# Scan inputs as three one-pass products of rounded halves, and eight scan steps without pair additions

## The chip, the cores and the metric

The kernel runs on one core of one Trainium2 chip. The metric is device time in microseconds (us) of one launch; three runs of the kernel before took 379.06, 379.07 and 379.25 us, median 379.07 us. One more execution was profiled. The five engines named below are TensorE (PE in the profile, with PEld for its weight loads), VectorE (DVE), ScalarE (ACT), GpSimd (POOL) and SyncE (SP, which only starts transfers here).

## The reference, cut to what matters

The program is a chain of six layers on an activation of 2 x 64 tokens and 1024 features: a quantised product with a context, a selective state-space layer, a base product with low-rank experts, an attention over the context, a grouped-query attention and a permuted MLP. Only the second layer is touched. Its core, for 2048 channels d and 16 states n, is a recurrence over the 64 tokens:

```python
delta = jax.nn.softplus(dt @ Wdt.T + dt_bias)

def step(state, xs):
    d_t, B_t, C_t, u_t = xs
    dA = jnp.exp(d_t[..., None] * A)
    state = dA * state + (d_t * u_t)[..., None] * B_t[:, None, :]
    y_t = jnp.einsum('bdn,bn->bd', state, C_t)
    return (state, y_t)
...
y = jnp.swapaxes(ys, 0, 1) + u * D_param
y = y * jax.nn.silu(gate)
return y @ W_out.T
```

The term `(d_t * u_t) * B_t` is called the scan input here, `d_t * u_t` is du.

## The kernel before, in words

Five engines run five programs written out by hand; semaphores alone order them, and each engine takes its instructions in the order of its program. A weight unit of 1 MB comes from HBM into one of seven ring slots as soon as the slot's last reader has signalled.

**The scan loop.** The 2048 channels are 16 blocks of 128 partitions, the 16 states are two halves of 8 (HN), so there are 32 steps (STEPS); step s is block s // 2 and half s % 2. A step's tile has 128 partitions (channels) and 1024 columns: 2 batches x 8 states x 64 tokens. A step goes through four engines:

- ScalarE, `decay(s)` (line 770): 8 exponentials make dA for the step. It runs up to three steps ahead of the scan.
- TensorE, `scan_input(s)` (lines 1086 to 1105): for each batch one float32 product of du (64 tokens on the rows of the array x 128 channels, line 1103) with `bdiag`, a diagonal spread of B (64 tokens x 512 columns). Batch 0 uses rows 0 to 63 of the array and batch 1 rows 64 to 127. The trace shows a float32 product as two records. The result is in two PSUM banks.
- VectorE, `scan(s)` (line 1611): one scan instruction over the 1024 columns, which reads dA and PSUM, and writes `state[s % 4]`.
- GpSimd (line 620): the state is multiplied by C. Then (line 623) it adds states 6 and 7 to states 4 and 5, the pair addition, so that 6 sums are left of 8. In the steps of `DVE_TIMES_C` (5, 11, 18, 24) VectorE makes the product with C instead (`times_c`, line 1617), and GpSimd only the pair addition.
- TensorE, `state_sum(s)` (line 1147): the 6 remaining states are summed in PSUM by products with the identity, 128 columns each. It stands three steps later in TensorE's order: step s of its loop (lines 1151 to 1162) is `scan_input(s)`, what else is due, one product of the gate projection (`gate_products(1)`, line 1027) in 16 of the steps, and `state_sum(s - 3)`.

What else is due in the loop: the transposes of du for the next 4 blocks (`turn_du`, line 936, at steps 4, 10, 16; ScalarE copies them out of PSUM bank 5 in `du_copy`, line 728), the delta of later blocks (`time_steps`, line 1056, at steps 2 and 6, and `softplus_out`, line 1589), the transposes of the gate (`turn`, at steps 8, 13, 19, 30), and on VectorE `gate_y` (lines 1624 and 1628) after steps 12, 20 and 28, the silu of the gate (line 1549). `scan_input(s)` waits for `scan(s - 2)`, whose banks it takes; `scan(s)` waits for `state_sum(s - 4)`, whose state tile it takes.

**After the loop.** TensorE goes from `state_sum(29)` straight into the output projection (`output`, line 1171, between the last sums), then through `split_products` (lines 979 and 986), where weights are split into a rounded high part (ScalarE, `high`, line 797) and the rest (VectorE, `low`, line 1654), both in the type float32r. `rounded` and `plain` are two names of one piece of SBUF, 8192 columns: the scan loop keeps bdiag, du and `state[0]` there, and the first split units take it afterwards. That is why ScalarE waits for `reduced` (line 829) ahead of `high(1)`.

**Ahead of the loop.** VectorE normalises B and C (line 1579), makes `bdiag` (line 1584), and after it waits for ScalarE's logarithm (line 1589); GpSimd spreads C (`cdiag`, line 596) once `bdiag` is there.

Of the kernel before, what the change touches and what calls it, by code (L numbers as in the profile page):

```python
# [12 lines left out]
ALU = mybir.AluOpType  # L13
ACT = mybir.ActivationFunctionType
AX = mybir.AxisListType.X
F32 = mybir.dt.float32
# [5 lines left out]
P = 128  # L22
B, L = 2, 64
# [3 lines left out]
UN = 512  # L27
# [5 lines left out]
DI = 2048  # L33
# [10 lines left out]
STEPS = 2 * DT  # L44
SUMS = 6
DIRECT = 1
DVE_TIMES_C = (5, 11, 18, 24)
STATES = 4


# [38 lines left out]
def perceiver(nc, dram, out):  # L89
# [7 lines left out]
    with ExitStack() as stack:  # L97
# [3 lines left out]
        def sem(name):  # L101
            return stack.enter_context(nc.semaphore(name))
# [18 lines left out]
        def carve(tile, start, *dims):  # L121
            size = 1
            for d in dims:
                size *= d
            ap = tile[:, start:start + size]
            if len(dims) == 2:
                ap = ap.rearrange("p (a b) -> p a b", a=dims[0])
            if len(dims) == 3:
                ap = ap.rearrange("p (a b c) -> p a b c", a=dims[0], b=dims[1])
            return ap  # L130
# [60 lines left out]
        sg = carve(arena, 6240, DT, P)  # L191
        cwide = carve(arena, 8288, NS * P)
        dA = carve(arena, 10336, 3, HN * P)
        state = [plain[:, 3 * HN * P:4 * HN * P]] + [carve(arena, 13408 + HN * P * i, HN * P) for i in range(STATES - 1)]
        cdiag = carve(arena, 23296, NS, L)
        ident2 = carve(arena, 24320, L)
        proj = carve(arena, 16480, 3, UN)
# [5 lines left out]
        rms_junk = carve(arena, 22976, R)  # L203
        dtT = carve(arena, 23040, P)
        half_ones = carve(arena, 23168, P)
        bdiag = plain[:, 0:NS * L].rearrange("p (n t) -> p n t", n=NS)
        du = plain[:, NS * L:NS * L + DI]
        sg_high = carve(arena_r, 4192 - UN, DT, P)
        sg_low = carve(arena_r, 6240, DT, P)

# [111 lines left out]
        delta_ready = sem("delta_ready")  # L322
        du_ready = sem("du_ready")
        duT_psum = sem("duT_psum")
        du_copied = sem("du_copied")
        bdiag_ready = sem("bdiag_ready")
        cdiag_ready = sem("cdiag_ready")
# [170 lines left out]
        def input_bank(s, b):  # L498
            return 2 * (s % 2) + b

        def rows_of(b):
            return slice(L * b, L * b + L)

        def wide(ap, count):

            n = ap.shape[1]
            return ap.rearrange("p (u n) -> p u n", u=1).to_broadcast([P, count, n])
# [39 lines left out]
        def _(pool):  # L547
# [57 lines left out]
            def states(s):  # L605
                return state[s % STATES].rearrange("p (b q) -> p b q", b=B)

            products = 0
            for s in range(STEPS - DIRECT):

                if s in DVE_TIMES_C:
                    pool.wait_ge(dve_prod, DVE_TIMES_C.index(s) + 1)
                else:
                    pool.wait_ge(scan_done, s + 1)
                    if s < 2:
                        pool.wait_ge(c_rest, 3)
                        pool.wait_ge(c_ready, 1)
                    c = cwide[:, HN * P * (s % 2):HN * P * (s % 2) + HN * P]
                    products += 1
                    pool.tensor_tensor(state[s % STATES], state[s % STATES], c, ALU.mult).then_inc(prod_ready, 1)  # L620
                    pool.wait_ge(prod_ready, products)
                v = states(s)
                pool.tensor_tensor(v[:, :, L * 4:L * 6], v[:, :, L * 4:L * 6], v[:, :, L * 6:L * 8],  # L623
                                   ALU.add).then_inc(pairs_ready, 1)
                if s == 1:
                    time_by_u(1)
                if s in Z_AT:
                    time_by_u(2 + Z_AT.index(s))
# [20 lines left out]
        def _(act):  # L649
# [75 lines left out]
            def du_copy(g):  # L725

                act.wait_ge(duT_psum, g + 1)
                act.activation(du[:, UN * g:UN * g + UN], psum[:, 5, :], ACT.Copy).then_inc(du_copied, 1)

            def c_copy(c):  # L730
                act.wait_ge(c_psum, 2)
# [57 lines left out]
            def high(m):  # L789

                arrived(act, split_units[m])
                if m >= 3:
                    act.wait_ge(*split_done[m - 3])
                if m % 3 == 2 and split_units[m - 3] < spare[0] < split_units[m]:

                    act.wait_ge(*last_use[spare[-1]])
                act.activation(unit_halves[m % 3][:, 0, :, :], slot(split_units[m]), ACT.Copy).then_inc(unit_high, 1)  # L797
# [23 lines left out]
                    act.dma_start(bk, dram["bk"].to_broadcast([P, D])).then_inc(bias_in, 16)  # L821


            high(0)
            act.wait_ge(gated, NB)
            act.dma_start(permi, dram["perm_row"].to_broadcast([P, D])).then_inc(perm_in, 16)
            act.dma_start(perm_coli, dram["perm_col"]).then_inc(perm_in, 16)
            act.wait_ge(dbu_ready, STEPS)
            act.wait_ge(reduced, STEPS - STATES + 1)
            high(1)  # L830
            gated_high(3)
            for m in range(2, 7):
# [98 lines left out]
        def _(pe):  # L931
# [70 lines left out]
            def turn(j):  # L1002

                pe.wait_ge(proj_sb, j + 1)
                if j >= 2 and j < NG:
                    pe.wait_ge(projT_read, j - 1)
                if j == NG:
                    pe.wait_ge(delta_ready, 4)
                if j > NG:

                    pe.wait_ge(du_copied, min(j - NG + 2, NG))
                if j == NB - 1:
                    pe.wait_ge(gated, NB - 1)
                transpose4(turn_bank(j), proj[:, j % 3, :], 0, projT_psum)
# [33 lines left out]
            def time_steps(g):  # L1048

                if g == 0:  # L1050
                    pe.wait_ge(const_ready, 5)
                    pe.wait_ge(dtT_ready, 1)
                if g >= 2:
                    pe.wait_ge(du_copied, g - 1)
                for k in range(GD * g, GD * g + GD):
                    last = pe.matmul(psum[:, z_bank(g), P * (k % GD):P * (k % GD) + P], wdtT[0:R + 1, P * k:P * k + P],
                                     dtT[0:R + 1, :], start=True, stop=True)
                last.then_inc(z_psum, 1)
# [27 lines left out]
            def scan_input(s):  # L1086

                if s % (2 * GD) == 0:
                    pe.wait_ge(du_copied, s // (2 * GD) + 1)
                if s == 0:  # L1090
                    pe.wait_ge(bdiag_ready, 1)
                    pe.wait_ge(c_rest, 2)
                if s == 1:
                    pe.wait_ge(c_rest, 3)
                    pe.wait_ge(c_ready, 1)
                if s >= 2:
                    pe.wait_ge(scan_done, s - 1)

                k = s // 2
                left = slice(P * k, P * k + P)  # L1100
                right = slice(HN * (s % 2), HN * (s % 2) + HN)
                for b in range(B):
                    last = pe.matmul(psum[:, input_bank(s, b), :], du[rows_of(b), left], bdiag[rows_of(b), right, :], start=True,  # L1103
                                     stop=True)
                last.then_inc(dbu_ready, 1)

            for j in range(NG):
# [25 lines left out]
            def state_sum(s):  # L1133

                paired = s < STEPS - DIRECT
                pe.wait_ge(*((pairs_ready, s + 1) if paired else (dve_prod, len(DVE_TIMES_C) + s - STEPS + DIRECT + 1)))
                k = s // 2
                g = k // GD
                if s % (2 * GD) == 0 and g < 2:
                    pe.wait_ge(delta_ready, g + 1)  # L1140
                if g >= 2:
                    pe.wait_ge(yg_ready, g - 1)
                cols = slice(P * (k % GD), P * (k % GD) + P)
                v = state[s % STATES].rearrange("p (b n t) -> p n b t", b=B, n=HN)
                count = SUMS if paired else HN
                for n in range(count):
                    last = pe.matmul(psum[:, 6 + g % 2, cols], ident[:, :], v[:, n, :, :],  # L1147
                                     start=(s % 2 == 0 and n == 0), stop=(s % 2 == 1 and n == count - 1))
                last.then_inc(reduced, 1)
# [258 lines left out]
        def _(dve):  # L1408
# [172 lines left out]

            dve.wait_ge(ssm_normed, 3)
            dve.wait_ge(const_ready, 6)
            dve.tensor_tensor(bdiag, wide(ident2, NS), along(ssm[:, R:R + NS], L), ALU.mult).then_inc(bdiag_ready, 1)

            def softplus_out(g):
                dve.wait_ge(softlog, g + 1)
# [4 lines left out]
            def c_rest_copy(c):  # L1592
# [4 lines left out]
            dve.wait_ge(delta_ready, 1)  # L1597
            dve.tensor_tensor(zbuf[:, 0, :].rearrange("p (k t) -> p k t", k=GD), delta[:, 0:GD, :], uc[:, 0:GD, :],
                              ALU.mult).then_inc(du_ready, 1)
            c_rest_copy(0)  # L1600
            c_rest_copy(1)
            c_rest_copy(2)

            def scan(s):
# [32 lines left out]
            for s in range(STEPS):  # L1637
                scan(s)
                if s in DVE_TIMES_C or s >= STEPS - DIRECT:
                    times_c(s)  # L1640
                if s == 1:
                    softplus_out(1)
                if s in Z_AT:
                    softplus_out(2 + Z_AT.index(s))
                if s in GATE_AT:
                    silu(NG + GATE_AT.index(s))
                if s >= 12 and (s - 12) % 8 == 0:
                    gate_y((s - 12) // 8)
# [16 lines left out]
                    last.then_inc(unit_low, 1)  # L1665

            gated_low(GATE_HALF)
            low(0)
            gate_y(NG - 1)
            low(1)  # L1670
# [291 lines left out]
```

## Time and profile before

| | |
|---|---|
| median of three runs | 379.07 us |
| the profiled execution | 379.14 us |
| its span, first to last instruction | 377.2 us |
| TensorE clock granted | 1.00 (2.4 GHz) on average over the span |
| busy: PE, DVE, ACT, POOL | 345.2, 270.6, 199.3, 121.4 us |
| the scan loop, first scan to end of the last product with C | 86.8 to 191.6 us of the span |

Times of rows are us from the start of the span. 1.94 us of the profiled execution lie around the span. In a timeline row the first number is the start and the second the time that the merged instructions took; brackets hold the engine's idle time before them and what ended it. In the chain of work that ended last, each piece begins where the one before it ended. The end of a matmul is modelled, and it lies some tenths of a microsecond behind the start of the next.

### The profile page before, as it was taken

How to read it: one execution, taken by the hardware profiler on the slowest of the kernel's cores; microseconds unless marked ns; L12 is line 12 of the kernel's file. 1: busy time of each engine (PE TensorE's matmuls, PEld its weight loads, DVE VectorE, ACT ScalarE, POOL GpSimd, SP SyncE). 2: the span in 40 equal slices, each digit the busy share in tenths (PEclk: the TensorE clock that was granted, in tenths of full speed). 3: DMA queues.
4: the chain of work that ended last, by engine and by line, in shares of the span. 5: the costliest groups of instructions: out<-in, count | busy, mean ns of one | idle time of the engine just before them, and what ended most of it. 6: DMA issues, size and time to landing. Idle time of an engine off the chain costs nothing.

```text
span 377.2 us, 5167 instructions
## 1 busy us (share of the span) xinstructions
PE 345.2 (92%) x1984; PEld 222.7 (59%) x1984; DVE 270.6 (72%) x355; ACT 199.3 (53%) x397; POOL 121.4 (32%) x96
## 2 busy tenths in 40 slices
PE   0688999999899989999999989899999999899996
PEld 0334444653566656666664877678343477787795
DVE  2776167757887999998967599896820798975381
ACT  1981234179999778597612564563012459251350
POOL 2600000025999889798930011012000020310000
PEclk9999999999999999999999999999999999999999
DMA  6999999563003011156037879699999996000001
GB/s 245 425 420 417 334 422 417 223 223 111 2 1 114 0 36 76 17 225 258 27 115 255 334 301 422 206 349 347 377 423 372 419 420 278 2 2 2 0 2 57
DMA packets 12967, 81.86 MB, mean 217 GB/s; under 512 B 2109, under 2 KB 2365, under 8 KB 3661
## 3 DMA queue, kind: packets, MB, share of 16 engines
q1 hardware_dynamic: 11614, 78.23, 53.2%
q10 hardware_dynamic: 1296, 3.22, 2.3%
q8 instruction: 16, 0.26, 0.3%
q14 instruction: 9, 0.07, 0.1%
q0 software_dynamic: 32, 0.07, 0.0%
HBM read 80.86 MB, written 0.52 MB: 216 GB/s over the span
## 4 chain that ended last, share of the span: by engine, by line
PE 61%; DVE 17%; POOL 9%; DMA 6%; ACT 3%; issue 2%; SPq 0%; DVEq 0%; POOLq 0%; ACTq 0%
PE psum L1027 13%; PE psum L979 8%; PE psum L1249 7%; PE psum L1147 7%; DMA ring<-in_ctx 6%; PE psum L1103 6%; POOL arena L620 4%; PE psum L986 4%; PE psum L1171 4%; PE psum L936 3%; DVE rounded L1654 3%; DVE arena L1611 2%; PE psum L1368 2%; PE psum L1403 2%; POOL plain L620 2%
## 5 line engine op out<-in xcount | busy, mean ns | idle before, releaser
L770 ACT ACTIVATE arena<-arena 128x126 f32<-128x126 f32 x256 | 76.5, 388 | 9.8 <-DVE arena L1611 9.2
L1027 PE MATMUL psum<-ring,hT 128*128 128x512 f32 x128 | 60.6, 602 | 0.8 <-ACT hT L686 0.8
L1611 DVE TENSOR_TENSOR_SCAN arena<-arena,psum 128x1024 f32<-128x1024 f32 x24 | 54.2, 2273 | 3.3 <-PE psum L1103 3.0
L560 POOL TENSOR_TENSOR small<-small 128x1 f32<-128x1 f32 x6 | 9.3, 1543 | 134.6 <-DVE small L1452 129.0
L620 POOL TENSOR_TENSOR arena<-arena 128x1024 f32<-128x1024 f32 x20 | 47.2, 2362 | 5.4 <-DVE arena L1611 5.4
L1654 DVE TENSOR_TENSOR rounded<-ring,rounded 128x2048 fp32r<-128x2048 f32 x16 | 36.5, 2286 | 17.0 <-ACT rounded L797 17.0
L1147 PEld LDWEIGHTS psum<-arena,ident 128*128 128x128 f32 x292 | 35.6, 192 | 12.9 <-issue 10.0
L797 ACT ACTIVATE rounded<-ring 128x2048 fp32r<-128x2048 f32 x16 | 30.6, 1913 | 19.5 <-PE psum L986 11.6
L1027 PEld LDWEIGHTS psum<-ring,hT 128*128 128x128 f32 x128 | 22.2, 190 | 27.1 <-issue 26.0
L1147 PE MATMUL psum<-arena,ident 128*128 128x128 f32 x292 | 37.3, 278 | 0.9 <-POOL arena L623 0.9
L1103 PE MATMUL psum<-plain 64*128 64x512 f32 x128 | 36.1, 641 | 1.7 <-DVE arena L1611 1.4
L979 PE MATMUL psum<-rounded,split 128*128 128x512 f32 x96 | 24.7, 399 | 2.5 <-DVE rounded L1654 1.9
L1249 PE MATMUL psum<-ring,arena 128*64 128x512 f32 x96 | 24.4, 593 | 0.0
L936 PEld LDWEIGHTS psum<-ident,arena 128*128 128x128 f32 x120 | 13.4, 140 | 14.5 <-issue 7.3
L979 PEld LDWEIGHTS psum<-rounded,split 128*128 128x128 f32 x96 | 17.5, 188 | 7.5 <-DVE rounded L1654 3.0
L936 PE MATMUL psum<-ident,arena 128*128 128x128 f32 x120 | 18.8, 280 | 3.3 <-DVE arena L1589 1.0
L623 POOL TENSOR_TENSOR arena<-arena 128x256 f32<-128x256 f32 x23 | 21.1, 920 | 1.6
L936 PE MATMUL psum<-ident,h 128*128 128x128 f32 x48 | 7.4, 304 | 15.1 <-DVE h L1463 11.8
L1611 DVE TENSOR_TENSOR_SCAN plain<-arena,psum 128x1024 f32<-128x1024 f32 x8 | 18.2, 2273 | 4.1 <-PE psum L1103 4.1
L675 ACT ACTIVATE arena<-ring,small 128x2048 uint8<-128x2048 f32 (+1 forms) x9 | 16.9, 1899 | 8.0 <-DMA ring<-in_ctx 8.0
L620 POOL TENSOR_TENSOR plain<-plain,arena 128x1024 f32<-128x1024 f32 x7 | 17.0, 2428 | 10.0 <-DVE plain L1611 10.0
L797 ACT ACTIVATE arena_halves<-ring 128x2048 fp32r<-128x2048 f32 x8 | 15.3, 1916 | 6.1 <-PE psum L986 5.6
(217 smaller groups left out, 577.8 us busy)
## 6 DMA issues: line engine op xcount, KB each, us to landing
ring<-in_w_in SPq DMA_DIRECT2D x16, 1024.0 KB, 14.5
ring<-in_ctx SPq DMA_DIRECT2D x13, 1024.0 KB, 11.3
ring<-in_w_out SPq DMA_DIRECT2D x8, 1024.0 KB, 4.8
ring<-in_ctx_t SPq DMA_DIRECT2D x7, 1024.0 KB, 5.1
ring<-in_w_base SPq DMA_DIRECT2D x4, 1024.0 KB, 4.8
ring<-in_x_wk SPq DMA_DIRECT2D x4, 1024.0 KB, 10.1
ring<-in_a_wo SPq DMA_DIRECT2D x4, 1024.0 KB, 10.9
ring<-in_x_wq SPq DMA_DIRECT2D x3, 1024.0 KB, 8.9
```

Of the source, the lines that this page charges most:

```text
L620: pool.tensor_tensor(state[s % STATES], state[s % STATES], c, ALU.mult).then_inc(prod_ready, 1)
L623: pool.tensor_tensor(v[:, :, L * 4:L * 6], v[:, :, L * 4:L * 6], v[:, :, L * 6:L * 8], ALU.add).then_inc(pairs_ready, 1)
L770: last = act.activation(to, of, ACT.Exp, scale=a_par[:, k, state_no:state_no + 1])
L797: act.activation(unit_halves[m % 3][:, 0, :, :], slot(split_units[m]), ACT.Copy).then_inc(unit_high, 1)
L936: last = pe.transpose(psum[:, bank, P * k:P * k + P], tile[:, c:c + P], ident[:, :])
L979: pe.matmul(psum[:, bank, :], left(0, k0 + k), unit[:, w, k, :], start=(start and k == 0 and w == 0), stop=False)
L1027: last = pe.matmul(psum[:, proj_bank(j), :], hT[:, k, :], slot(w_in + u)[:, k % UK, :], start=(k == 0), stop=(k == KT - 1))
L1103: last = pe.matmul(psum[:, input_bank(s, b), :], du[rows_of(b), left], bdiag[rows_of(b), right, :], start=True, stop=True)
L1147: last = pe.matmul(psum[:, 6 + g % 2, cols], ident[:, :], v[:, n, :, :], start=(s % 2 == 0 and n == 0), stop=(s % 2 == 1 and n == count - 1))
L1249: last = pe.matmul(psum[L * b:L * b + L, bank, :], left[:, UK * kh + k, L * b:L * b + L], slot(u0 + b)[:, k, :], start=(kh == 0 and k == 0 ...
L1611: dve.tensor_tensor_scan(state[s % STATES], dA[:, s % 3, :], psum[:, p:p + 2, :].rearrange("p a b -> p (a b)"), 0.0, ALU.mult, ALU.add).th ...
L1654: dve.tensor_tensor(unit[:, 1, :, :], slot(split_units[m]), unit[:, 0, :, :].bitcast(F32), ALU.subtract).then_inc(unit_low, 1)
```

## The change

1. du and B are each split into a high part, rounded to float32r, and the rest. `scan_input` makes three products for each batch, high x high, high x low and low x high, each of float32r, and sums them in PSUM: six matmuls take the place of two.
2. The high part of du is ScalarE's copy, in `du_copy`. The low part is a new VectorE instruction, `du_rest(g)`: once ahead of the loop, and after the scans of steps 5, 11 and 17. What waited for `du_copied` on TensorE (scan inputs of a new group, `time_steps`, `turn`) waits for the new semaphore `du_low`.
3. B is split by two small VectorE instructions, and VectorE makes two `bdiag` where it made one; `bdiag_ready` counts to 2.
4. In the eight steps of `UNPAIRED` the pair addition is left out, and `state_sum` sums 8 states where it summed 6.
5. `DVE_TIMES_C` is (9, 20): VectorE makes two products with C fewer, GpSimd two more.
6. `state[0]`, bdiag and du have other places. `high(0)` waits for the first 16 scan inputs; the wait for `reduced` goes from ScalarE's `high(1)` to VectorE's `low(0)`.

```diff
-DVE_TIMES_C = (5, 11, 18, 24)
+DVE_TIMES_C = (9, 20)
+UNPAIRED = (4, 7, 12, 15, 18, 23, 26, 29)
...
-        bdiag = plain[:, 0:NS * L].rearrange("p (n t) -> p n t", n=NS)
-        du = plain[:, NS * L:NS * L + DI]
+        bdiag = carve(rounded, 0, 2, NS, L)
+        du = [carve(rounded, 2 * UN * n, 2, UN) for n in (4, 5, 3, 2)]
+        b_split = carve(rounded, 6 * HN * P, 2, NS)
...
-                    products += 1
-                    pool.tensor_tensor(state[s % STATES], state[s % STATES], c, ALU.mult).then_inc(prod_ready, 1)
-                    pool.wait_ge(prod_ready, products)
-                v = states(s)
-                pool.tensor_tensor(v[:, :, L * 4:L * 6], v[:, :, L * 4:L * 6], v[:, :, L * 6:L * 8],
-                                   ALU.add).then_inc(pairs_ready, 1)
+                    product = pool.tensor_tensor(state[s % STATES], state[s % STATES], c, ALU.mult)
+                    if s not in UNPAIRED:
+                        products += 1
+                        product.then_inc(prod_ready, 1)
+                        pool.wait_ge(prod_ready, products)
+                if s in UNPAIRED:
+                    product.then_inc(pairs_ready, 1)
+                else:
+                    v = states(s)
+                    pool.tensor_tensor(v[:, :, L * 4:L * 6], v[:, :, L * 4:L * 6], v[:, :, L * 6:L * 8],
+                                       ALU.add).then_inc(pairs_ready, 1)
...
-                act.activation(du[:, UN * g:UN * g + UN], psum[:, 5, :], ACT.Copy).then_inc(du_copied, 1)
+                act.activation(du[g][:, 0, :], psum[:, 5, :], ACT.Copy).then_inc(du_copied, 1)
...
+            act.wait_ge(dbu_ready, 4 * GD)
             high(0)
...
             act.wait_ge(dbu_ready, STEPS)
-            act.wait_ge(reduced, STEPS - STATES + 1)
             high(1)
...
-                left = slice(P * k, P * k + P)
+                left = slice(P * (k % GD), P * (k % GD) + P)
                 right = slice(HN * (s % 2), HN * (s % 2) + HN)
-                for b in range(B):
-                    last = pe.matmul(psum[:, input_bank(s, b), :], du[rows_of(b), left], bdiag[rows_of(b), right, :], start=True,
-                                     stop=True)
+                for n, (a, w) in enumerate(((0, 0), (0, 1), (1, 0))):
+                    for b in range(B):
+                        last = pe.matmul(psum[:, input_bank(s, b), :], du[k // GD][rows_of(b), a, left],
+                                         bdiag[rows_of(b), w, right, :], start=(n == 0), stop=(n == 2))
...
-                count = SUMS if paired else HN
+                count = SUMS if paired and s not in UNPAIRED else HN
...
-            dve.tensor_tensor(bdiag, wide(ident2, NS), along(ssm[:, R:R + NS], L), ALU.mult).then_inc(bdiag_ready, 1)
+            step(dve.tensor_copy(b_split[:, 0, :], ssm[:, R:R + NS]))
+            step(dve.tensor_tensor(b_split[:, 1, :], ssm[:, R:R + NS], b_split[:, 0, :].bitcast(F32), ALU.subtract))
+            for w in range(2):
+                dve.tensor_tensor(bdiag[:, w, :, :], wide(ident2, NS), along(b_split[:, w, :].bitcast(F32), L),
+                                  ALU.mult).then_inc(bdiag_ready, 1)
...
+            def du_rest(g):
+                dve.wait_ge(du_copied, g + 1)
+                dve.tensor_tensor(du[g][:, 1, :], psum[:, 5, :], du[g][:, 0, :].bitcast(F32), ALU.subtract).then_inc(du_low, 1)
...
             c_rest_copy(1)
+            du_rest(0)
             c_rest_copy(2)
...
                     times_c(s)
+                if s - 1 in DU_AT:
+                    du_rest(DU_AT.index(s - 1) + 1)
...
             gated_low(GATE_HALF)
+            dve.wait_ge(reduced, STEPS - STATES + 1)
             low(0)
```

## Rows read from the trace of the kernel before

**Rows 1.** The page, part 1: busy us (share of the span) x instructions.

```profile
PE 345.2 (92%) x1984; PEld 222.7 (59%) x1984; DVE 270.6 (72%) x355; ACT 199.3 (53%) x397; POOL 121.4 (32%) x96
```

**Rows 2.** Stretch: its us; busy PE, PEld, DVE, ACT, POOL; clock; DMA share, GB/s.

```profile
109.91:188.27 78.36, 76.05 (x435) 48.49 (x435) 72.42 (x47) 62.65 (x197) 70.31 (x47) 1.00 0.25 89
```

**Rows 3.** Chain of work that ended last, in the loop: start, us, what.

```profile
103.48 1.71 POOL arena L623
...
121.32 1.53 PE psum L1147 x12
122.86 1.06 PE psum L1103 x4
123.92 1.05 PE psum L1027 x2
124.97 1.34 PE psum L1147 x12
```

**Rows 4.** Timeline of TensorE in the loop: its first group and where it stood idle.

```profile
109.91 1.13 PE L1103 MATMUL psum<-plain 64*128 64x512 f32 x4
...
133.59 1.13 PE L1103 MATMUL psum<-plain 64*128 64x512 f32 x4 [0.85 <-DVE arena L1611]
...
136.46 1.13 PE L1103 MATMUL psum<-plain 64*128 64x512 f32 x4 [0.20 <-DVE arena L1611]
...
160.11 1.13 PE L1103 MATMUL psum<-plain 64*128 64x512 f32 x4 [0.35 <-DVE arena L1611]
...
188.27 1.60 PE L1147 MATMUL psum<-arena,ident 128*128 128x128 f32 x12 [0.92 <-POOL arena L623]
```

**Rows 5.** Chain behind the loop: float32 products (L1171), float32r products (L979, L986).

```profile
198.22 8.59 PE psum L1171 x20
206.81 1.86 PE psum L979 x8
208.67 0.93 PE psum L986 x4
```

**Rows 6.** Timeline of TensorE, one-pass products of the first layer, two batches.

```profile
15.78 0.63 PE L963 MATMUL psum<-arena 128*64 128x512 bf16 x1
...
17.06 0.64 PE L962 MATMUL psum<-arena 128*64 128x512 bf16 x2
```

**Rows 7.** Timeline: VectorE's products with C and silu, GpSimd's product beside one.

```profile
103.38 1.23 DVE L1617 TENSOR_TENSOR arena<-arena 128x1024 f32<-128x1024 f32 x1
...
146.12 2.35 POOL L620 TENSOR_TENSOR arena<-arena 128x1024 f32<-128x1024 f32 x1
...
146.45 3.09 DVE L1617 TENSOR_TENSOR arena<-arena 128x1024 f32<-128x1024 f32 x1
...
151.66 0.66 DVE L1549 SCALAR_TENSOR_TENSOR arena<-arena,psum 128x512 f32<-128x512 f32 x1
```

**Rows 8.** The page, part 5: busy us, mean ns of one, idle before.

```profile
L620 POOL TENSOR_TENSOR arena<-arena 128x1024 f32<-128x1024 f32 x20 | 47.2, 2362 | 5.4 <-DVE arena L1611 5.4
...
L623 POOL TENSOR_TENSOR arena<-arena 128x256 f32<-128x256 f32 x23 | 21.1, 920 | 1.6
```

**Rows 9.** Timeline of the scan around GpSimd and TensorE at step 5.

```profile
101.08 2.26 DVE L1611 TENSOR_TENSOR_SCAN arena<-arena,psum 128x1024 f32<-128x1024 f32 x1
...
103.35 1.16 PE L1056 MATMUL psum<-arena 65*128 65x128 f32 x8
...
104.24 0.30 PEld L1027 LDWEIGHTS psum<-ring,hT 128*128 128x128 f32 x2
```

**Rows 10.** Timeline of VectorE behind the loop: the low halves of an activation.

```profile
221.03 1.28 DVE L1506 TENSOR_TENSOR split<-psum,split 128x512 fp32r<-128x512 f32 x2
```

**Rows 11.** Timeline ahead of the loop: bdiag, cdiag and VectorE's next instruction.

```profile
77.03 1.22 DVE L1584 TENSOR_TENSOR plain<-arena 128x1024 f32<-128x1024 f32 x1
...
78.34 1.90 POOL L596 TENSOR_TENSOR arena<-arena 128x1024 f32<-128x1024 f32 x1 [1.95 <-DVE plain L1584]
...
80.81 0.69 DVE L1589 SCALAR_TENSOR_TENSOR arena<-psum,arena 128x512 f32<-128x512 f32 x1 [2.55 <-ACT arena L723]
```

More of the change, by code:

```diff
@@ L193, in perceiver @@
         dA = carve(arena, 10336, 3, HN * P)
-        state = [plain[:, 3 * HN * P:4 * HN * P]] + [carve(arena, 13408 + HN * P * i, HN * P) for i in range(STATES - 1)]
+        state = [plain[:, 7 * HN * P:8 * HN * P]] + [carve(arena, 13408 + HN * P * i, HN * P) for i in range(STATES - 1)]
         cdiag = carve(arena, 23296, NS, L)
@@ L324, in perceiver @@
         duT_psum = sem("duT_psum")
+        du_low = sem("du_low")
         du_copied = sem("du_copied")
@@ L1009, in turn @@
                 if j > NG:
-                    pe.wait_ge(du_copied, min(j - NG + 2, NG))
+                    pe.wait_ge(du_low, min(j - NG + 2, NG))
                 if j == NB - 1:
@@ L1053, in time_steps @@
                 if g >= 2:
-                    pe.wait_ge(du_copied, g - 1)
+                    pe.wait_ge(du_low, g - 1)
                 for k in range(GD * g, GD * g + GD):
@@ L1088, in scan_input @@
                 if s % (2 * GD) == 0:
-                    pe.wait_ge(du_copied, s // (2 * GD) + 1)
+                    pe.wait_ge(du_low, s // (2 * GD) + 1)
                 if s == 0:
-                    pe.wait_ge(bdiag_ready, 1)
+                    pe.wait_ge(bdiag_ready, 2)
                     pe.wait_ge(c_rest, 2)
```

## The prediction

> **What bounds the kernel now.** I read first the busy times: TensorE leads with 92% of the span [rows 1], an average over stages. So I looked at the loop alone, by the chain of work that ended last. Up to about 108 us GpSimd's products and ScalarE's exponentials carry it; GpSimd's pair addition at 103.48 takes 1.71 us where the mean is 0.92, because VectorE's product at 103.38 is in its way [rows 3, 7, 8]. From there to the end of the loop nearly each piece of the chain is TensorE's. The table of stretches says the same by itself: from `scan_input(8)` at 109.91 to `state_sum(29)` at 188.27 TensorE is busy 76.05 of 78.36 us, VectorE 72.42, GpSimd 70.31 [rows 2]. The 2.3 us in which TensorE stood idle are four places: 0.85, 0.20 and 0.35 us behind a late scan, 0.92 us behind the last pair addition [rows 4]. Behind `state_sum(29)` TensorE runs on through the output projection [rows 5], so what this point gains is taken to the end, less what the last sums lose. The change is therefore priced mainly as TensorE's time in this stretch.
>
> **Scan input.** Before, the four records of a step take 1.06 us of the chain, as long as one product of the whole array with two records, 1.05 us [rows 3]: the two batches, on two halves of the rows, run side by side. In a long run such records follow every 0.43 us (20 in 8.59) [rows 5], so 0.86 us is streaming and 0.20 us lies at the borders of the group. Afterwards a batch has three one-pass products. float32r products of 512 columns follow each other every 0.2325 us (8 in 1.86, 4 in 0.93) [rows 5]. That one-pass products in two parts of the array run side by side is shown by the first layer, where two take 0.64 us and one 0.63 [rows 6], though there the parts are columns. No row shows float32r on half the rows, so this is bounded: below, no border, 3 x 0.2325 = 0.70 us; above, no overlap, 6 x 0.2325 + 0.20 = 1.60 us. I take 0.70 + 0.20 = **0.90 us**, since float32 on the same rows and one-pass products on columns both overlap, and the border is there for both kinds of group in rows 3. A step gains 0.16 us, not the quarter that one would expect of three passes for four.
>
> **Sums without pairs.** Of 1.53 us for 12 records [rows 3], 0.20 us is border, so four more records cost 1.33 / 3 = **0.44 us** of TensorE, in each of eight steps. GpSimd is freed of 0.92 us there [rows 8], which pays nothing while TensorE sets the pace, except at step 29 (below).
>
> **Products with C.** VectorE loses products 5, 11, 18 and 24 and gets 9 and 20. One takes 1.23 us where GpSimd stands still and 3.09 where GpSimd's product, started 0.33 us earlier, ends first (146.12 + 2.35 = 148.47, then 1.07) [rows 7]: the two engines exclude each other. GpSimd gets two products of 2.36 us each [rows 8].
>
> **du_rest.** 0.64 us each, the nearest row being the low half of an activation, also 512 columns from PSUM and a rounded copy, two in 1.28 us [rows 10]. It reads only one tensor in SBUF, as the silu does, which took 0.66 us beside GpSimd [rows 7]; I count no exclusion. The one behind scan 5 is on the path, since `time_steps` now waits for it and `state_sum(3)` is queued behind that on TensorE; the others stand two or more steps ahead of their readers (`turn`, `scan_input` of a new group) and count as VectorE's load only.
>
> **Ahead of the loop.** The split of B (two small instructions) and a second bdiag of 1.22 us fit into VectorE's 2.55 us wait for ScalarE [rows 11]. GpSimd's cdiag starts some 0.3 us later and is held up by the second bdiag: from 78.34 + 1.90 = 80.24 to about 81.6. TensorE's gate products fill the time until about then, so I count 0 to 0.3 us, and against it scan 0 starts earlier by the shorter scan input: nothing. Were that cover gone, the price would be the 1.2 us. ScalarE's copies keep their length. `high(0)` waits for scan input 15, which is half a loop earlier; `low(0)` waits for `state_sum(28)`, which stands ahead of the end of the loop: nothing. No transfer is moved but by the end of the loop.
>
> **The sum.** Scan 5 is not moved, because ScalarE and the scans before it set it: 101.08 + 2.26 = 103.34 [rows 9]. Then du_rest 0.64 gives 103.98. TensorE goes on with `time_steps` 0.89 (103.35 to 104.24) [rows 9], a gate product 1.05, `state_sum(3)` 1.34 [rows 3], scan input 0.90, `state_sum(4)` unpaired 1.53 + 0.44. `scan_input(8)` is at 110.13, 0.22 us later than before [rows 4], although GpSimd, now without the 1.71 us pair addition, is no longer what it waits for. From there to `state_sum(29)` TensorE had 76.05 us of work [rows 2]; 24 scan inputs gain 3.84, six unpaired sums (7, 12, 15, 18, 23, 26) lose 2.64: 74.85 us. Of the idle 2.3 us I keep 0.5: the first two places came from product 11 standing next to `gate_y(0)`, where product 9 is now three scans earlier; product 20 still stands next to `gate_y(1)`; and the last place shrinks by the pair addition of step 29, which is left out. That puts `state_sum(29)` at 185.48, 2.79 us earlier; it is itself 0.44 longer. Left: **2.35 us**. From the profiled execution's 379.14 us (span 377.2 and 1.94 around it) that gives 376.79; the median shown is 0.07 lower, so **376.7 us**.
>
> Is another engine in the way? VectorE in that stretch has one product less (three go, two come) and two du_rest more: 72.42 - 3.09 + 1.28 = 70.6 of 75.6 us, or 72.5 if the product that goes is a short one. GpSimd: 70.31 + 2.36 less six pair additions of 0.92, 67.2. Both have about the spare time that they had, so bursts can stop TensorE, totals can't.
>
> **The rivals.**
> - *Weight loads between the pairs* (slower). Six loads stand in a group where four stood, and each stream lasts half as long. If the two further pairs of loads are not hidden, each pays half a border, 0.10 us, and the scan input takes 1.10: 24 x 0.20 = 4.8 us more, **381.5 us**. It turns the sign from 0.05 us for each further pair (0.90 + 2.35 / 24 = 1.00). Against it: float32r products with a load each follow every 0.2325 us [rows 5], which leaves no room for an open load. On this the Trainium skill, *TensorE: Matmul & The Clock Gate*, section on packing small matmuls, says that a weight load overlaps with running matmuls only when its row group is another, and its section on LDWEIGHTS gives columns over 1.2 GHz; an estimate from these is 0.11 us for each load left open and 1.12 us for the scan input, the slower side. By that rule the loads of rows 5, for the same rows of the array, should have shown, and they don't; no row shows it for halves.
> - *No overlap of the two batches*: 1.60 us, 24 x 0.70 = 16.8 us more, **393.5 us**. For it only that no row shows float32r on half the rows.
> - *The idle places come back*: with product 20 and `gate_y(1)` behind one another VectorE can be held by GpSimd more than once, by up to 2 us in the product alone (3.09 for 1.07) [rows 7], and `gate_y(2)` stands ahead of scan 29, for which GpSimd's product 29 waits. At 2.3 us as before: 1.8 more, **378.5 us**.
> - *Borders shrink*: the first loads are fetched ahead and half the border goes, 0.80 us: 2.4 less, **374.3 us**.
>
> **How the numbers follow.** The forecast (375.8 to 377.6) has 0.52, the loads 0.11, no overlap 0.06, idle places 0.17, shrunken borders 0.14. A measurement of this kernel can tell about 0.2%, 0.76 us, from no change. Faster than 378.3: forecast, borders, and half of the idle places, 0.74. Within: the other half and the lightest of the loads, 0.10. Slower: 0.16. The range goes from 374.0 to 379.6: it leaves out the end of the borders (0.05), most of the loads (0.09) and no overlap (0.06).
>
> **What would show it.** In the changed profile: the six records of a step at about 0.90 us of the chain, pairs starting together and 0.23 us apart; unpaired sums of 16 records 0.44 us longer; `scan_input(8)` near 110.1 and `state_sum(29)` near 185.5; TensorE's idle places in between under 1 us in all; the stretch from `state_sum(31)` on unchanged. The forecast is wrong if a scan input takes over 1.0 us, if TensorE waits for scans by more than 2 us, or if the loop ends earlier and a later stage doesn't.

## The result, and the profile after

The changed kernel takes **376.55 us** (median of five runs, 376.54 to 377.97) where the kernel before takes 379.06 (five runs beside them, 378.99 to 379.25): ratio 0.9941, 95% interval 0.9924 to 0.9958. It is faster, by 2.5 us; the forecast was 376.7. The profiled execution took 376.54 us, its span is 374.7, the granted clock 1.00. The highest of the five runs had a mean clock of 0.995.

The page of the changed kernel, part 1 (columns as in [rows 1]):

```profile
PE 343.2 (92%) x2080; PEld 232.3 (62%) x2080; DVE 266.3 (71%) x360; ACT 199.8 (53%) x397; POOL 117.5 (31%) x90
```

TensorE has 96 matmuls more and is busy 2.0 us less. The same stretch as in [rows 2], from `scan_input(8)` to `state_sum(29)`:

```profile
110.34:185.36 75.02, 74.62 (x507) 55.58 (x506) 65.80 (x47) 62.09 (x195) 66.17 (x41) 1.00 0.27 93
```

75.02 us where there were 78.36: 1.43 us less work and 1.91 us less idle time. VectorE fell by 6.6 us. The chain of work that ended last, against [rows 3] and [rows 5]:

```profile
101.28 2.06 DVE arena L1630
...
103.46 0.68 DVE rounded L1616
...
104.18 1.16 PE psum L1064 x8
...
121.55 1.53 PE psum L1156 x12
123.08 0.89 PE psum L1112 x6
123.98 1.05 PE psum L1035 x2
125.03 1.34 PE psum L1156 x12
...
133.39 1.98 PE psum L1156 x16
...
195.69 8.59 PE psum L1180 x20
204.28 1.86 PE psum L987 x8
```

Line 1112 is `scan_input`, 1156 `state_sum`, 1035 the gate product, 1064 `time_steps`, 1180 the output projection, 987 the first stage behind it, 1616 `du_rest`, 1630 the scan (here that of step 5). The scan input is 0.89 us where it was 1.06, an unpaired sum 1.98 where a paired one is 1.53. GpSimd's 1.71 us pair addition of [rows 3] is gone from the chain, and `du_rest` stands in its place. The stages behind the loop start 2.53 us earlier (204.28 against 206.81) and keep their lengths. TensorE's timeline from 100 us to the end of the loop: the start of `scan_input(8)`, and each place where TensorE stood idle:

```profile
104.18 1.16 PE L1064 MATMUL psum<-arena 65*128 65x128 f32 x8 [0.90 <-DVE rounded L1616]
...
110.34 0.96 PE L1112 MATMUL psum<-rounded 64*128 64x512 f32 x6
...
182.91 0.96 PE L1112 MATMUL psum<-rounded 64*128 64x512 f32 x6 [0.40 <-DVE arena L1630]
```

In [rows 4] there were four idle places from `scan_input(8)` on; one of 0.40 is left. VectorE's timeline shows why the others went, and where the last one comes from (L1636 is the product with C, L1647 the second half of `gate_y`):

```profile
117.41 2.44 DVE L1636 TENSOR_TENSOR arena<-arena 128x1024 f32<-128x1024 f32 x1
...
128.04 0.95 DVE L1647 TENSOR_TENSOR arena<-arena 128x512 f32<-128x512 f32 x1
...
151.38 1.47 DVE L1636 TENSOR_TENSOR plain<-plain,arena 128x1024 f32<-128x1024 f32 x1
...
153.91 0.69 DVE L1647 TENSOR_TENSOR arena<-arena 128x512 f32<-128x512 f32 x1
...
178.72 1.94 DVE L1647 TENSOR_TENSOR arena<-arena 128x512 f32<-128x512 f32 x1
180.58 4.45 DVE L1630 TENSOR_TENSOR_SCAN arena<-arena,psum 128x1024 f32<-128x1024 f32 x2
```

Before, three products in this stretch took 2.41, 3.09 [rows 7] and 3.21 us; now two take 2.44 and 1.47. The `gate_y` instruction at 178.72 takes 1.94 us, where its two sisters take 0.95 and 0.69; the scans behind it are late for the scan input at 182.91.

### The profile page after: what moved, and what is told of

Read it like the earlier page. It is cut to its first block, busy times and chain, and to the rows that moved or that the text cites. A ratio compares the mean times of both kernels' runs of the same rounds, so it can differ in the third digit from the quotient of the medians.

```text
span 374.7 us, 5360 instructions
## 1 busy us (share of the span) xinstructions
PE 343.2 (92%) x2080; PEld 232.3 (62%) x2080; DVE 266.3 (71%) x360; ACT 199.8 (53%) x397; POOL 117.5 (31%) x90
## 4 chain that ended last, share of the span: by engine, by line
PE 56%; DVE 18%; issue 12%; ACT 6%; DMA 6%; POOL 1%; SPq 0%; DVEq 0%; ACTq 0%; POOLq 0%
PE psum L1156 12%; PE psum L987 8%; PE psum L1258 7%; DMA ring<-in_ctx 6%; PE psum L1112 6%; PE psum L994 4%; PE psum L1035 4%; PE psum L1180 4%; DVE rounded L1675 3%; PE psum L944 3%; ACT arena L778 2%; PE psum L1377 2%; PE psum L1412 2%; DVE arena L1630 2%; DVE small L1429 1%
## 5 line engine op out<-in xcount | busy, mean ns | idle before, releaser
L622 POOL TENSOR_TENSOR arena<-arena 128x1024 f32<-128x1024 f32 x22 | 52.1, 2371 | 6.4 <-DVE arena L1630 6.3
L1156 PEld LDWEIGHTS psum<-arena,ident 128*128 128x128 f32 x316 | 38.4, 192 | 9.6 <-issue 9.2
L1156 PE MATMUL psum<-arena,ident 128*128 128x128 f32 x316 | 39.8, 277 | 0.0
L1112 PE MATMUL psum<-rounded 64*128 64x512 f32 x192 | 30.9, 427 | 0.9 <-DVE plain L1630 0.5
L1112 PEld LDWEIGHTS psum<-rounded 64*128 64x128 f32 x192 | 15.5, 185 | 8.5 <-DVE arena L1630 1.5
```

What stands on the lines that cost most here:

```text
L622: product = pool.tensor_tensor(state[s % STATES], state[s % STATES], c, ALU.mult)
L1112: last = pe.matmul(psum[:, input_bank(s, b), :], du[k // GD][rows_of(b), a, left], bdiag[rows_of(b), w, right, :], start=(n == 0), stop=(n ...
```

## The experiments

Theory A is the prediction's: from step 7 on TensorE sets the pace, each part counts by TensorE's time, and the relief of the other two engines is worth what it keeps them from becoming the bound. Two rivals put the gain down to another engine: B to the two products with C that VectorE no longer makes (part 5), C to the eight pair additions that GpSimd no longer makes (part 4). All runs of the kernel before beside them had medians of 379.11 to 379.13 us.

**E1: float32 inputs, with parts 4 and 5.** The kernel before, with these lines and their branches alone:

```diff
-DVE_TIMES_C = (5, 11, 18, 24)
+DVE_TIMES_C = (9, 20)
+UNPAIRED = (4, 7, 12, 15, 18, 23, 26, 29)
```

> The kernel before with parts 4 and 5 of the change alone: eight unpaired steps and two products with C on VectorE, but float32 scan inputs, one bdiag and no du_rest. Theory A (TensorE paces the loop from step 7 on, so a part counts by TensorE's time): 24 scan inputs of 1.06 instead of 0.90 us add 3.8 us to the changed kernel, time_steps no longer waits for du_rest (0.8 us back): 379.0 to 380.2 us, no faster than before. Rival B (the gain of 2.5 us is VectorE's two products fewer and fewer exclusions with GpSimd): 376.0 to 376.6 us. Rival C (the gain is GpSimd's eight pair additions fewer): the same 376.0 to 376.6.

Measured: 379.77 us (379.72 to 379.88, ten runs), ratio 1.0015 (1.0005 to 1.0024). From TensorE's timeline (`scan_input` is line 1109 here):

```profile
109.84 1.13 PE L1109 MATMUL psum<-plain 64*128 64x512 f32 x4
...
182.71 1.13 PE L1109 MATMUL psum<-plain 64*128 64x512 f32 x4
```

No row of this timeline from 100 to 192 us has an idle time. So parts 4 and 5 take away all 2.3 us of [rows 4], and pay for it with longer sums: six of 0.44 in the stretch are 2.64, two more lie outside it. Alone they are no gain, which rules out B and C as the cause by themselves; on top of them the float32r inputs bring 379.77 - 376.55 = 3.2 us.

**E2: all steps paired.** The changed kernel with its two products on VectorE, but no unpaired step:

```diff
-UNPAIRED = (4, 7, 12, 15, 18, 23, 26, 29)
+UNPAIRED = ()
```

> The changed kernel without part 4: every step keeps its pair addition. Theory A, TensorE alone: eight sums are 0.44 us shorter, 3.5 us less, 373.0 us. A with GpSimd as the next bound: GpSimd gets eight additions of 0.73 us, 5.8 us, against some 6 us in which it now waits for scans; product 0 at 89.2, then 28 products of 2.44, 29 additions of 0.69, 3.7 us for du and some 3.5 us of exclusions put the last pair addition at about 185.5 to 186.5 and the run at 376 to 377.5 us. Rival C: 379 us or more, the eight additions all on the path.

Measured: 377.24 us (377.17 to 378.14, seven runs), ratio 0.9953 (0.9939 to 0.9966). TensorE's timeline:

```profile
97.23 0.63 PE L944 MATMUL psum<-ident,arena 128*128 128x128 f32 x4 [1.67 <-DVE arena L1602]
...
180.99 1.60 PE L1156 MATMUL psum<-arena,ident 128*128 128x128 f32 x12 [0.37 <-POOL arena L631]
...
184.13 1.60 PE L1156 MATMUL psum<-plain,ident 128*128 128x128 f32 x12 [0.56 <-POOL plain L631]
...
187.26 1.60 PE L1156 MATMUL psum<-arena,ident 128*128 128x128 f32 x12 [1.53 <-POOL arena L631]
```

TensorE has 8 x 0.44 = 3.5 us less to do than in the changed kernel, and the run is 0.7 us longer. At the end of the loop TensorE waits 2.46 us in all for GpSimd's pair additions (line 631): there GpSimd has become the bound. The eight unpaired steps buy GpSimd's time with TensorE's, and come out 0.7 us ahead.

The profiled run is one of three, of seven, at 377.95 to 378.14, all with a mean clock of 0.995. The table of stretches, TensorE alone (us, busy us, clock, DMA share, GB/s), shows where this one lost it:

```profile
94.00:98.00 4.00, 2.33 (x17) 0.99 0.00 0
98.00:102.00 4.00, 4.00 (x18) 0.58 0.01 4
102.00:106.00 4.00, 3.40 (x27) 1.00 0.00 0
```

After a stretch with TensorE busy for 2.33 of 4 us the granted clock fell to 0.58 on average, so most of the next 4 us ran at the level of 1.2 GHz.

**E3: the inputs alone.** Parts 1 to 3 and 6, with the pair additions and the products of the kernel before:

```diff
-DVE_TIMES_C = (9, 20)
-UNPAIRED = (4, 7, 12, 15, 18, 23, 26, 29)
+DVE_TIMES_C = (5, 11, 18, 24)
+UNPAIRED = ()
```

> The kernel before with the three-pass scan inputs alone (du_rest and two bdiag with them): every step paired, VectorE's products with C at 5, 11, 18, 24 as before. Theory A, TensorE alone: 24 x 0.16 less than before, 375.2 us. A with the others as next bounds: VectorE has 1.9 us of du_rest more and all its four products and exclusions, GpSimd its 31 additions, so TensorE stands idle for what it gains: 377.5 to 380.5 us. Rival B (products with C decide): 379 us, as before.

Measured: 383.44 us (381.12 to 385.34, four runs), ratio 1.0105 (1.006 to 1.015): the inputs alone are slower than the kernel before. TensorE's timeline in the fastest of these runs, which is the profiled one:

```profile
105.54 1.16 PE L1064 MATMUL psum<-arena 65*128 65x128 f32 x8 [2.16 <-DVE rounded L1616]
...
135.61 0.96 PE L1112 MATMUL psum<-rounded 64*128 64x512 f32 x6 [1.01 <-DVE arena L1630]
...
138.48 0.96 PE L1112 MATMUL psum<-rounded 64*128 64x512 f32 x6 [0.37 <-DVE arena L1630]
...
162.24 0.96 PE L1112 MATMUL psum<-rounded 64*128 64x512 f32 x6 [1.59 <-DVE arena L1630]
...
187.25 1.60 PE L1156 MATMUL psum<-plain,ident 128*128 128x128 f32 x12 [0.56 <-POOL plain L631]
...
190.38 1.60 PE L1156 MATMUL psum<-arena,ident 128*128 128x128 f32 x12 [1.52 <-POOL arena L631]
```

Both reliefs are missing at once: 2.97 us of waiting for late scans, 2.08 for GpSimd, against the 3.84 us that 24 scan inputs save and the 2.3 us of waiting that was there before. The first row is the lead-in: product 5 stands ahead of `du_rest` on VectorE, and TensorE waits 2.16 us. Then the clock falls, as in E2 (TensorE alone, same columns):

```profile
102.00:106.00 4.00, 1.84 (x15) 1.00 0.00 0
106.00:110.00 4.00, 4.00 (x19) 0.61 0.00 0
```

A loss against the changed kernel was expected, not one of this size: the median lies 2.9 us above the upper end. The mean clocks of the four runs were 0.996, 0.991, 0.991 and 0.987, in the order of their times. An estimate from these: length times missing clock is 1.5, 3.4, 3.5 and 5.0 us, which leaves 379.6 to 380.3, inside what was expected. Where the three unprofiled runs lost their clock isn't shown.

E2, which has part 5 but not part 4, waits for GpSimd in the stretch and for no late scan. So the two products fewer on VectorE take away the late scans, and the unpaired steps the waiting for GpSimd. Part 4 without part 5 was not run.

**E4: one batch after the other.** The loops of `scan_input` swapped, so that a batch's three products stand together and the other half of the rows has its first product in fourth place:

```diff
-                for n, (a, w) in enumerate(((0, 0), (0, 1), (1, 0))):
-                    for b in range(B):
+                for b in range(B):
+                    for n, (a, w) in enumerate(((0, 0), (0, 1), (1, 0))):
```

> The changed kernel with the six matmuls of a scan input in another order: three of batch 0, then three of batch 1. If products on the two halves of the rows overlap only where they stand next to each other in the order, a scan input takes 0.20 + 5 x 0.2325 = 1.36 us (one overlap) to 1.60 (none), and 24 x 0.46 to 0.70 us make 387 to 393 us. If TensorE fetches ahead over three matmuls and overlaps them all: 376.5 us.

Measured: 376.85 us (376.63 to 376.88, four runs), ratio 0.9933 (0.9917 to 0.995). The first row is TensorE's timeline of one group, the second that of the stretch from 139.20 to 139.25 alone:

```profile
139.21 0.98 PE L1112 MATMUL psum<-rounded 64*128 64x512 f32 x6
139.21 0.51 PE L1112 MATMUL psum<-rounded 64*128 64x512 f32 x2
```

In the chain the group takes 0.90 us, as before the swap. Two of its matmuls begin within those 0.05 us. The rows don't name the batch, so which two they are is inferred from the time of the group: if the fourth product, the first of the other batch, began behind the third, the group would take 0.20 + 5 x 0.23 = 1.36 us. At 0.90 us it must have begun ahead of the second and third, and is the second one in the row. The Trainium skill, *TensorE: Matmul & The Clock Gate*, section on packing small matmuls, has matmuls start strictly in program order; the 0.90 us of this group speak against that. The overlap does not hang on how the pairs are written down.

**E5: a fourth pair.** Low x low as well, which nothing needs:

```diff
-                for n, (a, w) in enumerate(((0, 0), (0, 1), (1, 0))):
+                for n, (a, w) in enumerate(((0, 0), (0, 1), (1, 0), (1, 1))):
...
-                                         bdiag[rows_of(b), w, right, :], start=(n == 0), stop=(n == 2))
+                                         bdiag[rows_of(b), w, right, :], start=(n == 0), stop=(n == 3))
```

> The changed kernel with a fourth pair in each scan input, low x low, which the sum doesn't need. Theory A: 0.23 us more in 25 scan inputs from step 7 on, and next to no idle time to take it up: 5.8 us, 382.3 us. Rivals B and C (TensorE is not what sets the pace): 376.5 to 378.5 us.

Measured: 381.88 us (381.77 to 381.89, four runs), ratio 1.0071 (1.0058 to 1.0084). From the chain:

```profile
126.65 1.34 PE psum L1156 x12
127.99 1.12 PE psum L1112 x8
```

A pair costs 0.23 us, the spacing of whole-array float32r products in [rows 5]: the streaming overlaps fully and the loads are hidden. Twenty-five scan inputs behind `time_steps(3)` make 25 x 0.23 = 5.75 us; the 0.40 us of waiting is gone, which leaves 5.35, and 5.33 were measured. TensorE's time goes to the end one for one.

**E6: du_rest one step earlier.** The instruction for step 5 stands behind scan 4 instead of scan 5:

```diff
-                if s - 1 in DU_AT:
-                    du_rest(DU_AT.index(s - 1) + 1)
+                if s == DU_AT[0] or s - 1 in DU_AT[1:]:
+                    du_rest(1 if s == DU_AT[0] else DU_AT.index(s - 1) + 1)
```

> The changed kernel with du_rest(1) one step earlier on VectorE, behind scan 4 instead of scan 5. Theory A: time_steps(3) no longer stands behind scan 5 and du_rest, TensorE is 0.9 us earlier at scan_input(8); some of it is lost again where the later scans 5 and 6 or GpSimd's product 4 set the time: 375.6 to 376.2 us, and no run with a clock below 1.0 near 104. If VectorE's order of scans decides: 376.5 to 377.1 us.

Measured: 375.90 us (375.76 to 377.91, six runs), ratio 0.9934 (0.9913 to 0.9954). TensorE's timeline:

```profile
97.32 0.63 PE L944 MATMUL psum<-ident,arena 128*128 128x128 f32 x4 [1.66 <-DVE arena L1602]
...
103.40 1.16 PE L1064 MATMUL psum<-arena 65*128 65x128 f32 x8
...
109.56 0.96 PE L1112 MATMUL psum<-rounded 64*128 64x512 f32 x6
```

`time_steps(3)` waits no longer and starts 0.78 us earlier, and so does `scan_input(8)`; 0.65 us of it are in the median. At the first stage behind the loop it is still 0.71 us (203.57 against 204.28): nearly all that the lead-in saves reaches the end. Two of the six runs took 377.83 and 377.91 us, both with a mean clock of 0.995, which was not expected. The wait of 1.66 us at 97.32 is still there, about as long as the one ahead of the fall in E2, and may be its cause; neither run was profiled.

**E7 to E10: other choices of the same steps.** If the cause is right, fewer unpaired sums and products placed where GpSimd gains from them must beat the changed kernel.

E7, the changed kernel with:

```diff
-DVE_TIMES_C = (9, 20)
-UNPAIRED = (4, 7, 12, 15, 18, 23, 26, 29)
+DVE_TIMES_C = (8, 16, 24, 29)
+UNPAIRED = (0, 2, 28)
```

> The changed kernel with other steps: only 0, 2 and 28 unpaired, and VectorE makes the products with C of steps 8, 16, 24 and 29, each away from its gate_y. Theory A: from step 7 on six sums of seven are 0.44 us shorter and the last one too, 3.1 us, if the four products of VectorE keep GpSimd's additions from becoming the bound: 373 to 375 us. If VectorE's products cost by their number, as with the four of the scan-inputs-alone run: 378 us or more.

E8, also with the early `du_rest` of E6, as E9 and E10 have it:

```diff
-DVE_TIMES_C = (9, 20)
-UNPAIRED = (4, 7, 12, 15, 18, 23, 26, 29)
+DVE_TIMES_C = (6, 7, 25, 29, 30)
+UNPAIRED = (0, 11, 28)
```

> The changed kernel with steps 0, 11 and 28 unpaired, VectorE's products at 6, 7, 25, 29 and 30, and du_rest(1) behind scan 4. Theory A: VectorE is ahead of TensorE at 6 and 7 and again at the end, so its products hold up nobody there, the sums are shorter as in the run before, and time_steps(3) starts earlier: 372 to 374.5 us. If the number of VectorE's products decides: 379 us or more.

E9, E8 without product 30:

```diff
-DVE_TIMES_C = (6, 7, 25, 29, 30)
+DVE_TIMES_C = (6, 7, 25, 29)
```

> The five-products run with the product of step 30 back on GpSimd. There TensorE stood idle for 1.12 us behind VectorE's products 29 and 30 and its last silu, ahead of the output projection. Theory A: VectorE reaches that silu about 1.2 to 2.3 us earlier, TensorE does not wait, 372.6 to 373.4 us; GpSimd's product and addition of step 30 end before state_sum(30), which stands behind three output products. If GpSimd is late there: 374 us.

E10, against E9:

```diff
-DVE_TIMES_C = (6, 7, 25, 29)
-UNPAIRED = (0, 11, 28)
+DVE_TIMES_C = (6, 7, 14, 16, 24, 29)
+UNPAIRED = (4, 28)
```

> The changed kernel with du_rest(1) behind scan 4, only steps 4 and 28 unpaired and VectorE's products at 6, 7, 14, 16, 24 and 29, three times as many as in the changed kernel. Theory A: sums are as short as they get (two unpaired, one of them ahead of the stretch where TensorE paces), 372.5 to 373.5 us if VectorE's exclusions fall where it is ahead. If the number of VectorE's products decides: 378 us or more.

Measured:

| | median us (lowest to highest, runs) | ratio to before (95%) |
|---|---|---|
| E7 | 374.34 (373.20 to 374.36, 4) | 0.9865 (0.9853 to 0.9878) |
| E8 | 373.97 (373.87 to 373.99, 4) | 0.9862 (0.985 to 0.9875) |
| E9 | 372.65 (372.56 to 373.18, 5) | 0.9826 (0.9812 to 0.9839) |
| E10 | 373.39 (372.70 to 374.42, 4) | 0.9848 (0.9829 to 0.9868) |

In the loop from 100 us on E7 still waits in TensorE's timeline at the lead-in, for a gate tile and once for GpSimd (why one of its four runs took only 373.20 us is not shown):

```profile
104.37 1.16 PE L1064 MATMUL psum<-arena 65*128 65x128 f32 x8 [0.44 <-DVE rounded L1616]
...
117.63 0.63 PE L944 MATMUL psum<-ident,arena 128*128 128x128 f32 x4 [0.45 <-DVE arena L1558]
...
143.15 1.61 PE L1156 MATMUL psum<-arena,ident 128*128 128x128 f32 x12 [0.35 <-POOL arena L631]
```

From 98 us to the end of the loop E8 waits once, because product 30 on VectorE stands ahead of the silu (line 1558) that the output projection needs:

```profile
184.51 2.81 PE L1180 MATMUL psum<-ring,arena 128*128 128x512 f32 x6 [1.12 <-DVE arena L1558]
```

E9 gives product 30 back to GpSimd and has that row at 183.26 with no wait. Its loop, in the table of stretches with the columns of [rows 2]:

```profile
110.00:180.00 70.00, 69.95 (x470) 51.45 (x468) 64.47 (x46) 60.73 (x196) 67.17 (x44) 1.00 0.30 99
```

TensorE is busy for 69.95 of 70 us. **E9 is the best version: 372.65 us, 6.5 below the kernel before and 3.9 below the changed one**, with VectorE making four products again and three steps unpaired. E10, with six products and two unpaired steps, is no better. Two of its runs took 372.70 and 372.74 us, level with E9; one took 374.04 at a clock of 1.00, which is not explained; the profiled one took 374.42 with a mean clock of 0.995. TensorE's timeline of that one:

```profile
97.36 0.95 PE L944 MATMUL psum<-ident,arena 128*128 128x128 f32 x4 [1.66 <-DVE arena L1602]
98.11 1.92 PE L1035 MATMUL psum<-ring,hT 128*128 128x512 f32 x2
```

Behind the wait of 1.66 us the gate product takes 1.92 us, where the changed kernel's takes 1.02 (97.61): the granted clock was 0.63 from 98 to 102 us, as in E2. From there to the end of the loop TensorE waits nowhere, and is busy for 70.00 of the 70 us from 110 to 180. So six products hold TensorE up as little as E9's four, while in E8 one of five, in a bad place, costs a wait of 1.12 us: the number of VectorE's products doesn't decide; whether TensorE waits does.

## Why the prediction was right

- **Scan input.** Forecast 0.90 us, measured 0.89 to 0.91, and 0.23 for one more pair (E5). The border of 0.20 us stayed, so borders did not shrink, and loads between pairs and no overlap of the batches (1.10 and 1.60 us) did not happen. The neighbours chosen for it, float32 on the same halves and one-pass products on columns, were the right ones.
- **Sums.** Forecast 0.44 us more for an unpaired one; the chain has 1.98 against 1.53.
- **Lead-in.** `du_rest` was to end at 103.98 and ended at 104.14; `scan_input(8)` was to start at 110.13 and started at 110.34. `du_rest` was sized right (0.68 us for 0.64, and E6 gives the wait back), but the sum held that scan 5 is not moved, and it started 0.20 us later, at 101.28 instead of 101.08 [rows 9]. Why is said under *Ahead of the loop*.
- **The stretch.** 74.85 us of work were forecast and 74.62 measured; 0.5 us of waiting kept, 0.40 found, though in another place: the 0.5 was kept for product 20 next to `gate_y(1)`, which held nothing up. `state_sum(29)`: forecast 185.48, measured 185.36. The idle places did not come back, though the mechanism of that rival is there once, for `gate_y(2)` ahead of scan 29 as it said (178.72, 1.94 us).
- **Behind the loop.** Its stages kept their lengths. 2.91 us at `state_sum(29)` less 0.44 is 2.47; 2.53 arrived.
- **Ahead of the loop.** Nothing was counted, with a doubt of 0 to 0.3 us; this was 0.20 us too little. The rows show where the cover by the gate products ended (1596 is `bdiag`, 599 `cdiag`, 1079 the product that reads it):

```profile
77.38 2.36 DVE L1596 TENSOR_TENSOR rounded<-arena,rounded 128x1024 fp32r<-128x1024 f32 x2
...
78.69 2.82 POOL L599 TENSOR_TENSOR arena<-arena 128x1024 f32<-128x1024 f32 x1 [2.37 <-DVE rounded L1596]
...
81.56 1.99 PE L1079 MATMUL psum<-arena 64*128 64x512 f32 x8 [0.20 <-POOL arena L599]
```

  The second `bdiag` holds GpSimd's `cdiag` up to 81.51 and TensorE waits 0.20 us for it. The shorter scan input makes that good for scan 0, as the sum had it (86.85, before 86.83), but ScalarE's chain carries it on: its copy of du starts at 84.17 where it was 83.97, and scan 5 comes 0.20 us late.
- **Luck in the total.** The 0.20 us that were missed ahead of the loop are made up for by the work of the stretch, which came out 0.23 us shorter than counted, so the total fits better than its terms.
- **Another term was mis-sized:** VectorE's load in the stretch, forecast 70.6 us, measured 65.80. The sum set off only one product of 3.09 us, because it took the two that came to be as long as two that went. In fact 8.71 us of products went and 3.91 came, and the three long `gate_y` instructions went from 5.21 to 3.58 us in all: fewer of VectorE's instructions met GpSimd's. The product at 117.41 did meet one: GpSimd's (116.38, 2.38 us) ended at 118.76, and VectorE's 1.09 us later. The Trainium skill, *SBUF — State Buffer*, section on who interferes with whom, has a VectorE instruction with two inputs in SBUF and a GpSimd instruction that reads SBUF exclude each other for a whole instruction; the trace agrees with these times. Another 1.33 us is no saving: the scan that began at 186.94, inside the stretch, now begins behind its end. The slip cost nothing, since VectorE's total was not the bound.

One reading was wrong without effect on the sum: from the first product with C to 108 us the chain before holds GpSimd's work but no piece of ScalarE's. ScalarE stands in the chain after, up to 96 us.

What the prediction did not see is how much parts 4 and 5 matter: it priced them as a cost and a small relief, and the scan inputs alone, without them, are slower than before (E3). They are needed, but eight unpaired steps are more than the loop needs, as E9 shows.

## What to carry to other kernels

Price a change on the bounding engine by the border and the spacing of its groups in the trace, not by passes: three one-pass products in place of float32's two records saved 0.17 of 1.06 us, with 0.20 us of border in both. When the bounding engine gets shorter, look at once for the next bound, in bursts and not in totals; where work can be traded between engines, choose the steps by where each engine waits. And move an instruction that a saved engine newly waits for ahead of the longer one in front of it.

## What the runs showed of the hardware that was not expected

- TensorE began the fourth matmul of a group, for the other half of the rows, in the same 0.05 us as the first (E4, by the reasoning given there), and the group took the same 0.90 us as with the pairs written side by side.
- After a stretch in which TensorE was busy for 2.33 (E2) or 1.84 (E3) of 4 us, the granted clock of the next 4 us was 0.58 and 0.61. The changed kernel has the wait of 1.66 us too (97.14) and ran on at 1.00 in its profiled execution, so it does not follow each time. Of the versions with a wait of 1.66 or 1.67 us there (the changed kernel, E2, E3, E4, E6, E10) 11 of 30 runs had a mean clock of 0.996 or less (in the profiled run of E3 the fall came behind another wait, the one of 2.16 us); of those with 0.79 to 1.26 us there (E1, E5, E7, E8, E9) none of 27. E7 to E9 have the shorter wait because step 0 is unpaired and its longer sum stands ahead of it. No experiment changed this wait alone, so that it causes the fall is not shown.
